# A fused cross-attention and FP4 feed-forward kernel: work moved from VectorE to ScalarE and POOL, down weights transposed by DMA, and a new order of calls

### What is the reference?

```python
def fp4_quant_dequant(x):                 # blocks of 16 along the last dimension
    xb = x.reshape(shape[:-1] + (shape[-1] // BLOCK, BLOCK))
    scale = jnp.maximum(jnp.max(jnp.abs(xb), axis=-1, keepdims=True) / 6.0, 1e-12)
    idx = jnp.searchsorted(_MID, jnp.abs(xb / scale))
    return (_GRID[idx] * jnp.sign(xb / scale) * scale).reshape(shape)

def fp4_linear(x, w):
    return jnp.einsum('bsk,nk->bsn', fp4_quant_dequant(x), fp4_quant_dequant(w))

# x (16, 512, 256), ctx_1024 (16, 64, 256), w_gate and w_up (704, 256), w_down (256, 704), all float32
scores = jnp.einsum('bld,bvd->blv', _layernorm(x), ctx_1024)
x = x + jnp.einsum('blv,bvd->bld', jax.nn.softmax(scores, axis=-1), ctx_1024)
z = _layernorm(x)
h = jax.nn.silu(fp4_linear(z, w_gate)) * fp4_linear(z, w_up)
x = x + fp4_linear(h, w_down)
```

### What does the change do?

- After the product, ScalarE copies the up half out of PSUM for tiles 1 to 6 (two parts each), and POOL multiplies it by silu; DVE keeps tiles 0 and 7. ScalarE copies and scales the down product of tiles 0 to 4, and POOL adds it to the rows. The attention of pair 3 goes the same way.
- The down weights are transposed by six DMA transposes on the SyncE queue in place of 34 transposes on TensorE and five copies on ScalarE. `dn_lo` is padded with zeros for it.
- The down products of tiles 5, 6 and 7 go to the banks of gate and up.
- The first piece of the weights is cut in two; its first half is divided on DVE, and the low factor of all pieces is made on DVE. POOL divides h of tile 1 and makes the scale factors of h for tiles 3 and 6 too.
- The block maxima of h are written in rows of four padded to six.
- The exponent of the tops is masked element by element. The zero products are 68 (some of them behind the z transposes) in other places.
- All five sequences of calls have a new order.

```diff
-    GU = [(0, 4), (4, 8), (8, CH)]
+    GU = [(0, 2), (2, 4), (4, 8), (8, CH)]
+    BANKS = [(0, 4), (4, 8), (8, CH)]
...
+        h_max = sb("h_max", [P, TILES, ODD, HB // ODD + TWO])
+        ffn_rows = sb("ffn_rows", [P, TILES, D])
+        up = [sb(f"up{n}", [P, F]) for n in range(2)]
...
         def down_view(n):
+            if n in DOWN_BANKS:
+                return gu_ps[:, DOWN_BANKS[n] * BANK:DOWN_BANKS[n] * BANK + D]
             return down_ps[:, 0:D]
...
+        DOWN_BANKS = {5: 0, 6: 1, 7: 2}
-        WLO_ON_POOL = (1,)
-        HS_ON_POOL = (0, 1, 2, 4, 5)
+        WLO_ON_POOL = ()
+        HS_ON_POOL = (0, 1, 2, 3, 4, 5, 6)
+        GATED_ON_POOL = (1, 2, 3, 4, 5, 6)
+        DOWN_ON_POOL = (0, 1, 2, 3, 4)
+        ATTENTION_ON_POOL = (3,)
...
+            def transpose_dn(c):
+                hi = dn_hi[:, c, :]
+                lo = dn_lo[:, c, :]
+                at = slice(c * P, (c + 1) * P)
+                sp.dma_start_transpose(out=wd[:, 0:LC, at], in_=hi[:, 0:LC * P]).then_inc(wd_loaded, 16)
+                sp.dma_start_transpose(out=wd[:, LC:HC, at], in_=hi[:, LC * P - F:HC * P - F]).then_inc(wd_loaded, 16)
+                sp.dma_start_transpose(out=wd[:, HC:HC + LC, at], in_=lo[:, 0:LC * P]).then_inc(wd_loaded, 16)
+
+            sp.wait_ge(dn_padded, 1)
+            sp.wait_ge(dn_wrapped, 1)
+            sp.wait_ge(w_lo_ready, PIECES)
+            transpose_dn(0)
+            transpose_dn(1)
...
+            def gate_times_up(n):
+                for part in range(PARTS):
+                    pool.wait_ge(silu_ready[part], n + 1)
+                    pool.wait_ge(up_saved[part], GATED_ON_POOL.index(n) + 1)
+                if n >= 2:
+                    pool.wait_ge(h_grid_ready, n - 1)
+                pool.tensor_tensor(h[n % 2][:], up[n % 2][:], silu[n % 2][:], ALU.mult).then_inc(h_ready[n], 1)
...
+            def add_down(n):
+                pool.wait_ge(down_saved, DOWN_ON_POOL.index(n) + 1)
+                rows = x1[n // PAIR][:, n % PAIR, :]
+                pool.tensor_tensor(rows, rows, ffn_rows[:, n], ALU.add).then_inc(rows_ready[n], 1)
...
+            def save_up(n, part):
+                act.wait_ge(gu_ready, len(BANKS) * n + (len(BANKS) if part else 1))
...
+                act.activation(by_chunk(up[n % 2][:])[:, c, :], up_view()[:, c, :], ACT.Copy,
+                               scale=gu_exp[:, 1:2]).then_inc(up_saved[part], 1)
...
+            def save_down(n):
+                act.wait_ge(down_ready, n + 1)
+                act.wait_ge(h_out_ready, n + 1)
+                act.activation(ffn_rows[:, n], down_view(n), ACT.Copy, scale=h_out[:, n:n + 1]).then_inc(down_saved, 1)
...
+            def save_attended(q, t):
...
+                act.activation(attended[q][:, t, :], mix_view(q)[:, t * D:(t + 1) * D], ACT.Identity, scale=p_inv[:, q, t:t + 1],
+                               accum_out=rows_attended[:, q, t:t + 1]).then_inc(attended_ready, 1)
...
+            def w_over_scale(k):
+                c, _ = chunks_of[k]
+                dve.wait_ge(w_inverted, k + 1)
+                v = rows_of_pairs(w_v[k][:], c)
+                dve.tensor_tensor(v, v, over_pairs(w_inv[:, own(k)], c), ALU.mult).then_inc(w_v_ready[k], 1)
...
-                dve.tensor_reduce(h_scale[:, n], h_blocks(h[n % 2][:]).rearrange("p j b t -> p b j t"), AX_XY, ALU.max,
+                dve.tensor_reduce(h_max[:, n, :, 0:HB // ODD], h_blocks(h[n % 2][:]).rearrange("p j (a b) t -> p a b j t", a=ODD), AX_XY, ALU.max,
...
+                elif n - 1 in GATED_ON_POOL:
+                    pe.wait_ge(silu_ready[1 if k else 0], n)
+                    pe.wait_ge(up_saved[1 if k else 0], GATED_ON_POOL.index(n - 1) + 1)
                 else:
                     pe.wait_ge(h_ready[n - 1], 1)
```

More of the change, by code:

```diff
@@ L124, in xattn_fp4_ffn_kernel @@
         x1 = [sb(f"x1_{q}", [P, PAIR, D]) for q in range(PAIRS)]
+        attended = [sb(f"attended{q}", [P, PAIR, D]) for q in range(PAIRS)]
+        rows_attended = sb("rows_attended", [P, PAIRS, PAIR])
         ln_vareps = [sb(f"ln_vareps{i}", [P, PAIR]) for i in range(2 * PAIRS)]
@@ L197, in xattn_fp4_ffn_kernel @@
         zT_ready, zT_saved = sem("zT_ready"), sem("zT_saved")
-        gu_ready, silu_ready = sem("gu_ready"), sem("silu_ready")
+        gu_ready, silu_ready = sem("gu_ready"), [sem(f"silu_ready{part}") for part in range(2)]
         h_ready = [sem(f"h_ready{n}") for n in range(TILES)]
@@ L211, in xattn_fp4_ffn_kernel @@
         down_ready = sem("down_ready")
+        up_saved = [sem(f"up_saved{part}") for part in range(2)]
         block = stack.enter_context(nc.Block())
@@ L463, in half_of_down_exponent @@
                 pool.tensor_scalar(dn_exp_half[:], dn_exp[:], 0.5, None, ALU.mult).then_inc(dn_half_ready, 1)
-            w_over_scale(0)
+            w_over_scale(1)
             rstd(0, 0)
-            w_over_scale(1)
             w_over_scale(2)
             rstd(0, 1)
-            rstd(0, 2)
+            w_over_scale(4)
             rstd(1, 0)
             w_over_scale(3)
-            w_times_scale(1, 1)
-            w_over_scale(4)
+            rstd(0, 2)
+            rstd(0, 3)
+            w_over_scale(5)
             rstd(1, 1)
-            rstd(1, 2)
-            rstd(0, 3)
             z_scale_high(1)
             z_scale_low(1)
-            z_scale_high(2)
[L481 to L485, removed]
+            z_over_scale(1)
+            add_attention(3, 0)
+            add_attention(3, 1)
+            sum_rows(3)
+            rstd(1, 2)
+            rstd(1, 3)
+            gate_times_up(1)
+            h_over_scale(0)
+            z_over_scale(2)
+            h_over_scale(1)
+            scale_times_exponent(0)
+            z_scale_high(2)
+            z_scale_low(2)
+            z_scale_high(3)
+            gate_times_up(2)
+            z_scale_low(3)
+            h_scale_high(0)
+            h_scale_high(1)
+            z_over_scale(3)
+            h_over_scale(2)
+            h_scale_low(0)
             half_of_down_exponent()
[L487 to L490, removed]
             out_factor(0)
             out_factor(1)
[L493 to L496, removed]
+            scale_times_exponent(1)
+            gate_times_up(3)
+            h_scale_low(1)
+            gate_times_up(4)
             h_over_scale(3)
-            h_scale_low(1)
-            z_scale_low(3)
             scale_times_exponent(2)
@@ L503, in _ @@
             h_over_scale(4)
+            out_factor(2)
+            gate_times_up(5)
+            scale_times_exponent(3)
+            h_scale_high(3)
+            gate_times_up(6)
             h_over_scale(5)
+            h_scale_low(3)
             scale_times_exponent(4)
@@ L507, in _ @@
             h_scale_low(4)
+            out_factor(3)
+            out_factor(4)
+            add_down(1)
             h_scale_high(5)
-            out_factor(2)
-            out_factor(3)
+            h_scale_high(6)
+            h_over_scale(6)
             scale_times_exponent(5)
             h_scale_low(5)
-            h_over_scale(6)
+            scale_times_exponent(6)
+            h_scale_low(6)
             h_over_scale(7)
-            out_factor(4)
             out_factor(5)
+            add_down(0)
+            add_down(3)
+            add_down(2)
+            add_down(4)
             out_factor(6)
@@ L583, in silu_of_gate @@
                 act.activation(by_chunk(silu[n % 2][:])[:, c, :], gate_view()[:, c, :], ACT.Silu,
-                               scale=gu_exp[:, 0:1]).then_inc(silu_ready, 1)
+                               scale=gu_exp[:, 0:1]).then_inc(silu_ready[part], 1)
+            def save_up(n, part):
+                act.wait_ge(gu_ready, len(BANKS) * n + (len(BANKS) if part else 1))
+                if n == 0:
+                    act.wait_ge(w_exp_ready, 1)
+                if n >= 2:
+                    act.wait_ge(h_ready[n - 2], 1)
+                c = chunks_of_part(part)
+                act.activation(by_chunk(up[n % 2][:])[:, c, :], up_view()[:, c, :], ACT.Copy,
+                               scale=gu_exp[:, 1:2]).then_inc(up_saved[part], 1)
             def h_magnitude(n):
@@ L618, in _ @@
             sum_x(0, 0)
+            squares(0, 0, 0)
             sum_x(0, 1)
-            squares(0, 0, 0)
             squares(0, 0, 1)
+            save_ctxT()
+            w_magnitude(1)
             exps(0, 0)
             exps(0, 1)
+            save_probsT(0)
             sum_x(1, 0)
+            sum_x(1, 1)
             squares(0, 1, 0)
-            save_probsT(0)
-            sum_x(1, 1)
+            squares(0, 1, 1)
+            w_magnitude(2)
             sum_x(2, 0)
+            squares(1, 0, 0)
@@ L644, in _ @@
+            w_magnitude(4)
             squares(0, 3, 0)
             squares(0, 3, 1)
-            w_magnitude(2)
+            exps(2, 1)
+            exps(2, 0)
+            save_gu(0)
+            save_gu(1)
+            z_magnitude(0)
+            save_probsT(2)
+            save_gu(2)
```

(254 more changed lines are left out.)

361 lines of the change are left out of this document (142 added, 219 removed).

### What does the profiler show before the change?

How to read it: one execution, slowest core, us unless ns; L and a number is a source line. 1 busy time by engine, 2 the same in 40 slices (tenths; PEclk the granted TensorE clock), 3 DMA queues, 4 the chain that set the end, 5 groups by cost and what they waited for, 6 DMA issues and landing times.

```text
span 106.9 us, 1904 instructions; the slowest of 8 cores (105.1 to 106.9 us)
## 1 busy us (share of the span) xinstructions
PE 89.1 (83%) x599; PEld 54.1 (51%) x599; DVE 90.7 (85%) x230; ACT 67.1 (63%) x143; POOL 42.7 (40%) x69
## 2 busy tenths in 40 slices
PE   5983999449999948869796959799999997799980
PEld 2251546125676833524644434448556476576650
DVE  1534899999669999999999999999999999798901
ACT  4016499679749999926799558958176173754230
POOL 6053249647753060090540592920264705710000
PEclk9999769965559999999999999999999999999999
DMA  3999995000000000000000000000000200020211
GB/s 72 228 272 291 280 336 212 0 0 9 3 0 0 0 0 0 0 0 6 0 0 0 0 3 3 0 0 6 0 0 0 104 0 0 0 98 0 101 52 49
DMA packets 2969, 5.69 MB, mean 53 GB/s; under 512 B 336, under 2 KB 720, under 8 KB 2960
## 3 DMA queue, kind: packets, MB, share of 16 engines
q1 hardware_dynamic: 2960, 5.57, 16.9%
HBM read 4.52 MB, written 1.05 MB: 52 GB/s over the span
## 4 chain that ended last, share of the span: by engine, by line
PE 50%; DVE 28%; issue 8%; ACT 6%; DMA 3%; POOL 2%; SPq 0%; DVEq 0%; POOLq 0%
PE gu_ps L1351 17%; PE down_ps L1374 10%; PE down_ps L1377 6%; PE down_ps L1230 4%; PE hT_ps L1362 3%; DMA w_v<-w_gu_dram 3%; DVE h L921 3%; PE mag_ps L1268 3%; PE mag_ps L1249 2%; DVE w_grid L821 2%; POOL w_v L395 2%; ACT hT L599 2%; DVE z_grid L906 2%; DVE z L901 2%; PE hT_ps L1303 2%
## 5 line engine op out<-in xcount | busy, mean ns | idle before, releaser
L1351 PE MATMUL gu_ps<-wgu,zT 128*128 128x512 f16 (+1 forms) x144 | 30.1, 361 | 4.5 <-DVE h L921 3.0
L1351 PEld LDWEIGHTS gu_ps<-wgu,zT 128*128 128x128 f16 x144 | 13.5, 97 | 18.8 <-ACT zT L573 3.0
L408 POOL TENSOR_TENSOR h<-h,h_inv 128x704 f32<-128x704 f32 x7 | 11.0, 1565 | 18.1 <-DVE h_inv L935 18.1
L1374 PE MATMUL down_ps<-wd,hT 128*128 128x256 f16 x88 | 16.7, 274 | 1.2 <-DVE x L997 0.8
L1230 PE MATMUL down_ps<-idle_load 128*128 128x512 f16 x47 | 16.2, 487 | 1.2 <-DVE idle_load L1000 1.2
L599 ACT ACTIVATE hT<-hT_ps 128x640 f16<-128x640 f16 (+1 forms) x16 | 11.5, 755 | 6.4 <-PE hT_ps L1362 6.1
L583 ACT ACTIVATE silu<-gu_ps,gu_exp 128x256 f32<-128x256 f32 (+1 forms) x16 | 8.7, 555 | 9.6 <-PE gu_ps L1351 9.4
L395 POOL TENSOR_TENSOR w_v<-w_v,w_inv 128x1024 f32<-128x1024 f32 (+2 forms) x5 | 9.8, 1974 | 8.1 <-DVE w_inv L766 8.1
L1377 PE MATMUL down_ps<-wd,hT 128*128 128x256 f16 (+1 forms) x48 | 11.4, 273 | 0.0
L389 POOL TENSOR_TENSOR ln_rstd<-ln_vareps,minus_half 128x2 f32<-128x2 f32 x8 | 5.9, 740 | 11.5 <-DVE ln_vareps L731 11.5
L743 DVE TENSOR_REDUCE w_scale<-w_v 128x32 f32<-128x512 f32 (+3 forms) x6 | 5.5, 911 | 5.8 <-DMA w_v<-w_gu_dram 5.8
(11 more groups left out here) (120 smaller groups left out, 177.6 us busy)
## 6 DMA issues: line engine op xcount, KB each, us to landing
x_in<-x_dram SPq DMA_DIRECT2D x4, 256.0 KB, 9.0
xT_in<-xT_dram SPq DMA_DIRECT2D x4, 256.0 KB, 8.8
out_dram<-x SPq DMA_DIRECT2D x3, 256.0 KB, 2.3
w_v<-w_dn_dram SPq DMA_DIRECT2D x2, 352.0 KB, 9.1
w_v<-w_gu_dram SPq DMA_DIRECT2D x2, 256.0 KB, 3.1
w_v<-w_gu_dram SPq DMA_DIRECT2D x1, 512.0 KB, 6.8
w_v<-w_gu_dram SPq DMA_DIRECT2D x1, 384.0 KB, 8.0
out_dram<-x SPq DMA_DIRECT2D x2, 128.0 KB, 1.7
```

Of the source, the lines that this page charges most:

```text
L408: pool.tensor_tensor(v, v, over_h_blocks(h_inv[:, n]), ALU.mult).then_inc(h_v_ready[n], 1)
L1351: last = pe.matmul(gu_ps[:, a * P:b * P], zT[q][:, t, zh, c, :], wgu[:, wh, c, a * P:b * P], start=(i == 0), stop=(i == len(steps) - 1))
L1374: last = pe.matmul(down_view(n), hT[n % 2][:, ch, :], wd[:, ch, :], start=(ch == 0), stop=(ch == HC - 1))
```

### What were the times without the change?

| | us |
|---|---|
| median of 3 runs | 110.16 |
| lowest and highest | 108.79, 111.06 |
| the profiled execution: its own time | 109.0 |
| its span on the slowest core | 106.9 |
| TensorE (PE) busy | 89.1 |
| VectorE (DVE) busy | 90.7 |
| ScalarE (ACT) busy | 67.1 |
| GpSimd (POOL) busy | 42.7 |

### What was predicted before the run?

VectorE and TensorE together were taken to bound the kernel from 55 us on. VectorE's 9.9 us off less 1.2 back left 8.7; some four fifths, 7.2 us, brought 110.2 to 103.0 us, range 98.5 to 107.8.

### Did it help?

The kernel now needs 5.0% less time.

| | before | after |
|---|---|---|
| median, us | 110.58 | 103.97 |
| lowest to highest, us | 108.79 to 111.06 | 103.67 to 104.36 |
| ratio, 95% interval | | 0.950 (0.938 to 0.962) |
| span of the slowest core, profiled execution | 106.9 | 102.3 |
| DVE, PE busy, slowest core | 90.7, 89.1 | 85.0, 91.5 |

The account below looks back on a forecast made before the run.

Parts of the forecast that it names:

- That VectorE and TensorE bind together: From 55 us on, both engines bound the kernel; VectorE busy 14.85 and 14.63 of 15 us, TensorE all 15 in the latter.
- The sum for VectorE: Multiplies 5.6 us, down additions 2.4, one division and two attention additions leave: 9.9 us, less 1.2 of weight work, 8.7 net.
- Four fifths of VectorE's saving on the path: TensorE being full from 70 to 85 us, some four fifths of the 8.7 us would shorten the kernel: 7.2 us.
- That the product's banks come free earlier: Tile stage: product buffers come free after two ScalarE copies per part, without waiting for VectorE; no time was given.
- The first adverse way: Two-buffered tile chain grows by 1.1 us copies and 0.6 slower multiply, 8.5 us over five tiles; time about 110 us.
- The second: Down-weight DMA transposes, startable near 57 us, hold the first down product, wanted near 75; time then 114 us.
- the bound of 31: Down-weight DMA transposes, about 1.2 MB: up to 31 us one after another, about 4 us at 290 GB/s.

### Why was the prediction right, and which step was off?

The forecast was 103.0 us, and the kernel takes 103.97 (110.58 before). The main cause is that VectorE has less to do in the tile stage, from the first silu to the end: its busy time there fell from 56.0 to 51.7 us, its idle time hardly moved (6.8 to 6.4 us), and the stage fell from 62.8 to 58.1. That VectorE's time sets the stage is shown by putting time back: with 5.8 us of VectorE work added and every order kept, the stage was 64.7 us, and the kernel's executions took 107.65 to 111.35 us (109.74 to 110.75 before). What is not isolated is the part of the new order, which kept VectorE's idle time from growing. TensorE's own relief is too small for the 4.7 us: its busy time in the stage fell by 1.0 us.

**That VectorE and TensorE bind together: right.** It was read from one window where VectorE was busy 14.63 and TensorE 15.00 of 15 us. In the kernel after, adding 5.8 us of VectorE work lengthened the stage by 6.6 us; doubling 66 transposes on TensorE (3.4 us busy) lengthened it by 3.3. The kernel before was not tried in this way. Which stretch belongs to which engine was not settled.

**The sum for VectorE, 9.9 us off, 1.2 back, 8.7 net: this step was off, in size.** VectorE's busy time fell by 5.7 us on the slowest core (90.7 to 85.0) and by 4.3 us in the stage. The instructions that the sum names did leave VectorE, and took 10.1 us with them. Two terms are wrong and nearly cancel: two tiles' scale factors of h, 1.1 us, went to POOL as well and are not in the sum, and the instructions on the weights take 2.5 us more, not 1.2. What was missed beyond that is that some VectorE instructions get longer beside a busier POOL. In the stage the 16 scalings of h (fp16, two inputs from SBUF) took 7.98 us before and 9.48 after. The same instructions by factor, before on core 0 and then after on core 4 (min, median and max ns, first and last start, forms):

```profile
L989 DVE TENSOR_TENSOR h_hl<-h_grid,h_scale_hi x8: 512/522/531, 63.1 to 98.4; 128x704 f16<-128x704 f16 x8
L989 DVE TENSOR_TENSOR h_hl<-h_grid,h_scale_lo x8: 511/520/530, 63.6 to 98.9; 128x704 f16<-128x704 f16 x8
```

```profile
L1101 DVE TENSOR_TENSOR h_hl<-h_grid,h_scale_hi x8: 509/604/743, 58.9 to 89.2; 128x704 f16<-128x704 f16 x8
L1101 DVE TENSOR_TENSOR h_hl<-h_grid,h_scale_lo x8: 512/520/1023, 62.1 to 90.1; 128x704 f16<-128x704 f16 x8
```

The shortest are as short as before, the longest twice as long, so it is a wait now and then and not a lower speed. On core 4 seven of the 16 take over 0.55 us, and five of these end 0.37 to 0.39 us after the end of the POOL instruction that was running when they started: the multiply by up in two cases, a division by a scale in three. So the six moved multiplies are not the whole of it: with them back on VectorE the 16 scalings still took 9.65 us. The four first rounding passes of z (two SBUF inputs) went from 2.7 to 3.4 us in the same way. These two groups are 2.2 us of the 3.0 between 8.7 and 5.7. The first rounding pass of h, which reads one input from PSUM, took 7.0 us both times. The Trainium skill, "SBUF — State Buffer", section "Who interferes with whom", calls the port pair that VectorE shares with GpSimd an exclusive lock, and "GPSIMD Engine Reference", section "Specifications", names instructions with two SBUF inputs or in a two-port mode as those it touches. By that rule the trace agrees: with the down additions back on VectorE, one scaling of 0.52 us took 1.97 us, ending 0.38 us behind a POOL multiply that had begun 0.08 us before it.

**Four fifths of VectorE's saving on the path: the total is near by luck.** The 7.2 us forecast (four fifths of 8.7 are 7.0) compare with 6.6 measured. But four fifths of the 4.3 us that VectorE really lost in the stage would have been 3.4; the stage gave 4.7, all of that saving and a little idle time, and the other 2 us are ahead of it or between executions: the slowest core before spans 106.9 us in the profile but 107.7 to 109.6 us in the fourteen executions timed later, with a lowest granted clock of 0.92 to 0.94; after it spans 101.9 to 102.6 us at 0.95. That the zero products and the new order of the first 40 us bring this is argued from the clocks, not isolated; a core that keeps its clock does reach the first silu at 39.4 us, where most cores before need 42.4.

**That the product's banks come free earlier was mentioned and given no time: it has one.** With the multiplies alone back on VectorE, even in an order adapted to it, VectorE's busy time rose by 4.9 us over that of the kernel after, but its idle time by 8.0, and the kernel took 116.83 us, 1.056 of before. TensorE then waited 12.0 us for the multiply, 2.5 us in the kernel before. So the copies on ScalarE are part of what the new order stands on; this does not say how much of the 4.7 us they are, since the old order reached the same idle time without them.

**The first adverse way, slower multiplies and copies in series: it did not come.** POOL's multiply took 1.81 us, 0.87 more than VectorE's, more than the 0.6 forecast, but VectorE had other tiles' work meanwhile. The room on POOL was used up: it was busy 14.77 and 14.71 of 15 us in the two windows from 55 to 85 us.

**The second, the DMA transposes hold the first down product: it did not come.** They were issued from 57.3 us on core 4, the last at 64.9, and landed a median 2.9 us after their issue; the first down product began at 67.9 with TensorE busy up to it. They took about 10 us in all, a third of the bound of 31, and were done just in time: the last landed near 67.8 us, if it took the median. Putting the down transposes back on TensorE and ScalarE lengthened the stage from 58.1 to 61.8 us, of which TensorE's added busy time is 1.7 us; the rest is not traced to them.

### What carries over to other kernels?

Before moving work from VectorE to POOL, count what it does to VectorE's instructions with two SBUF inputs: here 2.2 us, about a quarter of the 8.7 us of forecast relief, came back as longer instructions. Where two engines are full, a microsecond off either counts only as long as the order of calls keeps the hand-over; try an added microsecond on each with the order untouched, which told more here than undoing parts, where undoing one part alone cost 3.5 to 16 us of stage, against a gain of 4.7 for the whole. And look at all cores: the one with the low clock sets the time, and products of zeros, meant to keep the clock up, stand in its way at half rate. With 15 left of the 34 ahead of the first gate product the kernel took 102.63 us, 0.927 of before against 0.950, although more cores lost clock.

### What did the runs show of the hardware?

- The granted clock fell to its lower level (0.50 of 2.4 GHz, 1.2 GHz) from 20 to 25 us on core 0 after, while TensorE was busy 5.00 of 5 us there, and stayed at 1.00 on core 4 in the same program. Nine zero products took 4.02 us against 2.12.
- From 10 to 15 us, both at 1.00, TensorE had been busy 3.80 of 5 us on core 0 and 3.64 on core 4. From 15 to 20 us core 0 was already at 0.72 and did 17 matmuls in 4.37 us busy, core 4 did 26 in 4.43. What tells the two cores apart is not shown.
- A DMA transpose from SBUF to SBUF of a strip of 128 partitions by 640 or 768 fp16 took about 1.3 us on the queue (one of the six on core 4 took 2.3) and a median 2.9 us to landing.
- A copy of 128x128 fp16 on VectorE, 0.21 us in the kernel before, took 1.66 us beside a POOL multiply, with the down transposes back on TensorE.
- VectorE's rounding passes of h with one input from PSUM and one from SBUF took 0.88 us each before and 0.88 to 0.89 after, although POOL is busier (42.7 and 64.2 us).
